# A fused graph, attention and expert kernel: projections with every fourth block sum, four pairs with base rows from DRAM, W1 by ScalarE's queue

## The diff under test

Five things change. The projections come after every fourth sum instead of every third, so they end at position 106 and not 81. Four pairs instead of three take base rows from DRAM. W1's eight loads are issued by ScalarE and not by SyncE. For the second-to-last pair the send, the wait for it, the fetches and the slots stand 4.5 to 7 positions earlier. VectorE's preparation of the spare rows (`spare_hot`) stands three positions ahead of TensorE's matmuls on it (`spare`), where both had one position.

```diff
-WAIT_PAIRS = 3
+WAIT_PAIRS = 4
...
-QKV_AT, QKV_STEP = 3, 3
+QKV_AT, QKV_STEP = 3, 4
 QKV_END = QKV_AT + QKV_STEP * NT + 3
 SLOT_STEP = 6
+SLOT_LAG, LAST_LAG = 36, 29
...
         for name, d in ROUTE:
+            d = {"send": 17.5, "landed": 22}.get(name, d) if p == PAIRS - 2 else d
             at.append((end + d, 1, name, p, 0))
...
-        pos = max(end + 36, pos)
+        pos = max(end + (SLOT_LAG if p != PAIRS - 2 else LAST_LAG), pos)
...
-                at.append((max(pos - 12, end + 29.5), 8, "fetch", k, 0))
+                at.append((max(pos - 12, end + (29.5 if p != PAIRS - 2 else 22.5)), 8, "fetch", k, 0))
...
-                at.append((end + 16 + 2 * e, 2, "spare", e, 0))
+                at.append((end + 16 + 2 * e, 2, "spare_hot", e, 0))
+                at.append((end + 19 + 2 * e, 2, "spare", e, 0))
...
         @block.sync
-                if name == "w1in":
-                    sp.wait_ge(kv_added, NT)
-                    for b in range(2):
-                        sp.wait_ge(q_stored[b], 16 * ((NT + 1 - b) // 2))
-                    load_w(0)
...
         @block.scalar
+                if name == "w1in":
+                    act.wait_ge(kv_added, NT)
+                    for b in range(2):
+                        act.wait_ge(q_stored[b], 16 * ((NT + 1 - b) // 2))
+                    for e in range(NE):
+                        act.dma_start(w1l[:, e, :, :].bitcast(F32), by_expert(W1, e)).then_inc(w_loaded[0], 16)
...
         @block.vector
-                if name == "spare":
+                if name == "spare_hot":
...
-                    if e == NE - 1:
-                        dve.wait_ge(other_mm, NE)
-                        dve.tensor_copy(spare_f[:, :], spare_p).then_inc(spare_set, 1)
+                if name == "spare" and p == NE - 1:
+                    dve.wait_ge(other_mm, NE)
+                    dve.tensor_copy(spare_f[:, :], spare_p).then_inc(spare_set, 1)
```

More of the change, by code:

```diff
@@ L583, in _ @@
             sp.wait_ge(slots_set, 1)
[L585 to L588, removed]
             def load_keep(t):
@@ L595, in _ @@
             load_keep(1)
-            load_w(1)
+            for e in range(NE):
+                sp.dma_start(w2l[:, e, :, :].bitcast(F32), by_expert(W2, e)).then_inc(w_loaded[1], 16)
             for name, p, q in plan:
```

## What the kernel has to compute

```python
xn = _layernorm(x)                                     # x: 3125 x 256
# gnn: 50000 edges
gathered = edge_val[:, None] * xn[edge_col]
support = segment_sum(gathered, edge_row, 3125)
g = relu(support @ weight)
# linear attention, 8 heads of 32, feature map elu + 1
q, k, v = fm(xn @ wq + bq), fm(xn @ wk + bk), xn @ wv + bv
kv = einsum('blhd,blhe->bhde', k, v)                   # over all nodes
out = einsum('blhd,bhde->blhe', q, kv) / (q . sum(k) + 1e-6)
x = x + g + (out @ wo + bo)
# experts: 8, two of them for each node
xn2 = layernorm(x) * gamma + beta
w = softmax(top_2(xn2 @ Wr + br))
y = sum_e w_e * (gelu(xn2 @ W1[e] + b1[e]) @ W2[e] + b2[e])
return x + y
```

## The kernel as it stood

| what | before |
|---|---|
| median of 3 runs | 1165.55 us (1164.7 to 1166.54) |
| profiled execution, its own time | 1163.52 us |
| its span in the trace | 1161.6 us |
| busy, TensorE matmul / VectorE / ScalarE / GpSimd | 853.8 / 666.8 / 235.5 / 622.4 us |
| gathers of table rows (L696), 450 | 465.4 us busy, 1034 ns each |
| sends of routed rows (L705), 50 | 63.3 us busy, 1267 ns each |
| adds to the output (L715), 56 | 91.2 us busy, 1628 ns each |
| projections: one tile of q, k, v each | 4.36 us, from about 252 to 362 us |
| W1's issues on SyncE (L588) | about 366 to 371.5 us |
| last gathered block's stretch ends | about 1015 us |

### Profiler output for the unedited kernel

The page is one execution under the profiler, slowest core; times in us unless marked ns, Lnnn a source line. Parts: engine busy times, 40 slices in busy tenths (PEclk is TensorE's granted clock), DMA queues, the critical chain, the costliest instruction groups (busy, mean ns, idle before and its releaser), DMA issues.

```text
span 1161.6 us, 14896 instructions
## 1 busy us (share of the span) xinstructions
PE 853.8 (74%) x4316; PEld 657.4 (57%) x4316; DVE 666.8 (57%) x1845; ACT 235.5 (20%) x550; POOL 622.4 (54%) x571
## 2 busy tenths in 40 slices
PE   1327765549997456689787869797878788768995
PEld 1215554539996345567565647475656565555774
DVE  6498999936765585465454545453636455552221
ACT  1113310014552120012111102021212111112442
POOL 0000000057877465477777777777777778741232
PEclk9999987669999676569788979797988969977998
DMA  5201121075557533244545454544445444433332
GB/s 154 70 9 32 35 86 40 1 226 152 132 137 216 175 103 91 68 126 105 131 118 124 113 127 108 122 110 114 128 115 131 109 130 107 124 59 84 46 56 36
DMA packets 81313, 120.56 MB, mean 104 GB/s; under 512 B 16593, under 2 KB 62272, under 8 KB 81236
## 3 DMA queue, kind: packets, MB, share of 16 engines
q0 software_dynamic: 36064, 72.86, 26.5%
q1 hardware_dynamic: 42340, 44.72, 12.6%
q10 hardware_dynamic: 2832, 2.03, 0.7%
HBM read 90.96 MB, written 28.55 MB: 103 GB/s over the span
## 4 chain that ended last, share of the span: by engine, by line
PE 40%; DMA 18%; DVE 17%; issue 11%; POOL 9%; ACT 2%; SPq 2%; POOLq 0%; DVEq 0%; ACTq 0%
PE bank L899 11%; DMA rows<-table,slot_col 7%; POOL rows L696 6%; DMA out<-y,x_blk 6%; PE bank L912 4%; DMA x_in<-in_x 3%; DVE fields L1135 3%; POOL out L715 3%; PE bank L909 2%; DVE seen L1084 2%; DVE hot_lane L1126 2%; PE bank L879 2%; DMA x<-base 2%; PE bank L1000 1%; PE bank L856 1%
## 5 line engine op out<-in xcount | busy, mean ns | idle before, releaser
L696 POOL DMA_INDIRECT rows<-table,slot_col x450 | 465.4, 1034 | 405.5 <-DVEq L1173 236.7
L899 PE MATMUL bank<-rows,onehot 128*125 128x256 f32 x900 | 301.1, 445 | 94.7 <-DMA rows<-table,slot_col 94.5
L899 PEld LDWEIGHTS bank<-rows,onehot 128*125 128x125 f32 x900 | 170.8, 216 | 142.0 <-DMA rows<-table,slot_col 105.5
L715 POOL DMA_INDIRECT out<-y,x_blk x56 | 91.2, 1628 | 102.4 <-DMA out<-y,x_blk 48.2
L1383 DVE TENSOR_TENSOR h_l<-bank,h_h 128x512 fp32r<-128x512 f32 x56 | 38.7, 691 | 130.8 <-ACT h_h L816 130.7
L705 POOL DMA_INDIRECT routed<-z,to_row x50 | 63.3, 1267 | 25.9 <-issue 23.8
L1188 DVE TENSOR_TENSOR onehot<-lane_row,slot_row 128x750 f32<-128x750 f32 x75 | 70.3, 937 | 9.3 <-PE bank L899 6.3
L1021 PE MATMUL bank<-w2h,h_h 128*128 x224 | 72.2, 322 | 0.0
L1190 DVE TENSOR_TENSOR onehot<-onehot,slot_w 128x750 f32<-128x750 f32 x75 | 70.6, 941 | 2.6
L1135 DVE TENSOR_TENSOR fields<-mask,vals 128x600 bf16<-128x600 bf16 x102 | 70.7, 764 | 0.0
L1380 DVE TENSOR_TENSOR x_l<-bank,x_h 128x256 fp32r<-128x256 f32 x56 | 23.4, 417 | 81.6 <-ACT x_h L806 81.6
(11 more groups left out here) (243 smaller groups left out, 1516.6 us busy)
## 6 DMA issues: line engine op xcount, KB each, us to landing
x_blk<-routed SPq DMA_DIRECT2D x56, 129.0 KB, 3.0
rows<-table,slot_col POOLq DMA_INDIRECT x450, 3.3
w2l<-in_L_ffn_W SPq DMA_DIRECT2D x8, 512.0 KB, 11.4
w1l<-in_L_ffn_W SPq DMA_DIRECT2D x8, 512.0 KB, 10.4
table<-g_out SPq DMA_DIRECT2D x25, 125.0 KB
extra<-zeros SPq DMA_DIRECT2D x8, 390.6 KB
x_keep<-in_x SPq DMA_DIRECT2D x25, 125.0 KB
extra_in<-extra SPq DMA_DIRECT2D x25, 125.0 KB
```

What stands on the lines that cost most here:

```text
L696: pool.indirect_dma_start(rows[:, x_ % RING, :], None, table, bass.IndirectOffsetOnAxis(ap=slot_col[:, x_ // C, x_ % C:x_ % C + 1], axis=0))\
L715: pool.indirect_dma_start(out, bass.IndirectOffsetOnAxis(ap=x_blk[:, k % XBUF, D + 1:ROW].bitcast(I32), axis=0), y[:, k % YBUF, :], None, ...
L899: pe.matmul(agg[t % 2][0:T, :], onehot[:, (i * parts_of(0) + part) % 2, x_ % PER_PAIR % PART, :], rows[:, x_ % RING, :], start=c == 0, sto ...
```

## Expected

GpSimd's queue was taken to bound the stretch where the change acts. W1's queue 12, spare split 12 and tail 2, less 2 for slower gathers, made 24 us: 1165.5 becomes 1142 us, range 1124 to 1161.

## Measured

Run time went down by 1.3%.

The changed kernel takes 1150.04 us (median of 4 runs, 1144.64 to 1152.62); the kernel before, run beside it, 1165.12 us (1159.18 to 1166.54). The ratio is 0.9874, 95% interval 0.9825 to 0.9923: faster by 1.3%. The profiled execution took 1152.62 us, its span is 1150.7 us (before: 1163.52 and 1161.6).

What follows compares the result with a forecast made beforehand.

Steps and rivals of the forecast that it cites:

- the spare split: Third GpSimd idle gap (460:500, 13.9 us): spare matmuls no longer wait for VectorE in lockstep, 10 to 12 us back.
- W1 through ScalarE's queue: First GpSimd idle gap (380:420, 17.2 us): base rows no longer wait behind W1 on SyncE's queue, about 12 us back.
- Projections at every fourth sum and the fourth pair: Projection stretch and first pairs: 25 more blocks done early, little gain by itself, loss near 2 us from slower gathers.
- The forecast of the stretch itself: Projection stretch: GpSimd bounds it at 1.41 us a gather; it ends about 30 us later with 25 more blocks done.
- a ring that is not full: Start of the pairs: TensorE begins them with GpSimd's ring of 12 blocks not full, hiding stalls of several us.
- a wait that the prediction said would stay: Middle GpSimd idle gap (420:460, 6.4 us): base rows stored and read again just after their sum, now for pair 3.
- The strongest way to the other side: Pressed pairs: a fourth pair costs 12.5 us idle, nothing won at W1, about 1175 us; slower had chance 0.13.
- The tail: End of the kernel: the last pair's first slot may come some 2 us earlier.
- The serial adds: End of the kernel: seventeen adds in series, each 3.82 us of transfer and a good 1 us of issue, stay.

## Looking back

### Why the prediction was right in its direction and range, and where its steps missed

The forecast was 1142 us in a range of 1124 to 1161; measured were 1150.0 us, against 1165.1 before. The direction and the range held. Of the forecast gain of 24 us two thirds came, and the parts of it come from other places than the forecast said.

**The main cause of the gain is the spare split**, VectorE's preparation of the spare rows placed ahead of TensorE's matmuls on them. TensorE's eight small groups of spare matmuls stood at the same place of the plan as the VectorE one-hots that they read. VectorE works through its own routing chain in order, so TensorE waited at nearly each of them and held the block sums queued behind; the ring of gathered blocks stayed full and GpSimd, which paces this stretch, stood. The change has VectorE three positions ahead. Alone on the kernel before, this part brought 1163.9 to 1146.0 us (ratio 0.9837, 0.9791 to 0.9882); the eight took 28 us instead of 41, and GpSimd's idle time between 460 and 500 us (the stretch less its busy time less 0.302 us for each of its instructions) went from 13.9 us to none. Taken out of the changed kernel it cost all of the gain (1164.0 us, ratio 1.0014). The prediction named this mechanism rightly and gave it 10 to 12 us; the term was under-sized, it is 14 us by the one run and 18 by the other.

**W1 through ScalarE's queue, forecast at 12 us, gave nothing that shows.** With W1 issued by SyncE again the changed kernel took 1149.7 us against 1150.0. This is the step that failed. The prediction took the first pair's base load as standing behind W1 in SyncE's queue (13.90 us) and did not ask what the other parts would put ahead of it. With the projections later, the load stands behind the store of tile 5 in SyncE's order; it was issued at 396.98 us, W1 from 391.25 us on, and it took 21.19 us. With W1 held back until the base rows had landed it took 9.08 us. So what made the load long is W1's 4 MB in flight, from whichever queue. The Trainium skill, DMA: Bandwidth & Descriptors, section "Issuing engines are not separate DMA queues", states that transfers started by different engines run on the same 16 DMA engines and interleave, so that a second issuing engine saves only issue time. By that rule the traces agree: the load landed 26.9 us after W1's first issue with W1 on the other queue, and 27.1 us after it with W1 in its own. GpSimd's idle time in 380 to 420 us did fall from 17.2 to 6.6 us, near the 12 us forecast, but that is a coincidence: with W1 on SyncE it was 6.8 us, and with the two constants (every fourth sum, fourth pair) alone on the kernel before 6.9 us. The later projections moved the stall on: the first attention result, at 387.20 us before, comes at 418.19 us.

With the constants put back in the changed kernel, the first add of an attention result came at 375.75 us, where the kernel before with the spare split alone had 384.26. There the load was issued at 362.81 us, before W1 began at 364.56. Order in time did it, and the other queue was what allowed the order. Even so GpSimd's idle time in 380 to 420 us fell by 6 us (15.4 to 9.2), half of the forecast. That kernel was at 1139.5 us, 6.5 us below the one with the split alone; the ratios' intervals (0.9763 to 0.9856 and 0.9791 to 0.9882) overlap, and 0.7 us of it are the tail's by the traces.

**Projections at every fourth sum and the fourth pair, forecast at nothing lost beyond 2 us and some stalls hidden, cost time.** Alone on the kernel before the two constants gave 1166.1 against 1162.9 us (ratio 1.0043, 1.0017 to 1.0070). Put back in the changed kernel they gave 1139.5 instead of 1150.0 us. In the changed kernel that is 10 us by the medians and 8 us by the ratios, whose intervals overlap slightly. The forecast of the stretch itself was near (1.41 us a gather, measured 1.39; 30 us later, measured 27, and 22 to 23 in the other traces with these constants). The rest of the step missed: it held that a ring that is not full hides stalls of several us, and it is the wait between the end of the projections and the first attention result that grew, from 360.24 to 387.20 us before (27 us) to 386.98 to 418.19 us (31 us), against 16 us (359.48 to 375.75 us) in the kernel with the constants put back. A ring of 12 blocks at 1.3 us holds 16 us, which does not hide that. Then four pairs are pressed together: GpSimd idles 17.1 us from 460 to 540 us, where it is saturated once the constants are put back. In that stretch the fourth pair's rows, stored and at once read again, take 10 us of the chain (481.70 to 491.91 us), a wait that the prediction said would stay. The strongest way to the other side that the prediction gave, a fourth pair with its own idle time of 12.5 us and nothing won at W1, was thus in part at work: nothing was won at W1, but alone on the kernel before the constants added 4.8 us of idle time and 3 us of time, and the spare split outweighed it. The 1175 us given for it do not come out of its figures: 1165.5 and 12.5 make 1178, and with the 12 us forecast for the split taken off it is 1166. How the cost of the constants divides between the late base load and the pressed pairs was not settled. Holding W1 back won 10 us by the medians but 4 us by the ratios, with intervals that overlap widely; it shortened the wait for the first attention result from 31 to 27 us, and the idle times (25.9 against 15.4 us) say that something is left.

**The tail** was forecast at 2 us and is 1.8 us by the traces: from the clearing of the fill rows to the end 118.3 us instead of 120.1. Over all traces it is 118.3 to 118.5 us in the five kernels with the earlier slots and 119.1 to 120.3 us in the three without, so 0.6 to 2 us. The serial adds stay: from the last one that stood long for its slot to the end it takes 82.8 us (from 1067.88 us) against 83.2 (from 1078.35 us). The chain of the changed kernel runs through TensorE's slots there, since the second-to-last add starts 0.1 us after its slot is done, but the adds are just as close behind one another as before. This was not run by itself.

In sum: 14 to 18 us from the split and 1 to 2 from the tail, nothing that shows from W1's queue, less what the constants take. That the total fell within the range is in part luck: a term forecast at 12 us that gave nothing and a cost that was not foreseen were partly made up by a split worth more than was given for it. The parts do not add up exactly, since the idle time that one leaves is what another can take. GpSimd's idle time in 380 to 540 us orders the kernels nearly as their times do: 45.0 us idle at 1166.1, 40.2 at about 1164, 33.1 at 1150.0, 24.5 at 1146.0 and 15.4 at 1139.5 us; only the one with W1 held back is off, 25.9 us idle at 1140.3. An idle time is that of one traced execution, which can lie some us from the median (1133.5 us where the median is 1139.5).

### What to carry to other kernels

Where several engines follow one plan in order, a small helper step whose producer and consumer share a position couples both engines' whole queues; put the producer a few positions ahead. When a stage is moved, write down the order of each queue again, DMA issues included: a load that used to go first may now stand behind a wait, and behind the bulk transfer that it has to share the DMA engines with. When a change has several parts, time one alone and one taken out; here one part carried more than the gain and another took a good part of it back.

### What the runs showed of the hardware that was not expected

A load of 250 KB from DRAM took 9.08 us without W1 in flight. Beside W1's 4 MB its length went by when it was issued, not by the queue: in the four kernels with the later projections and W1 ahead of it, it landed 26.9 to 27.2 us after W1's first issue, whether W1 came from the same issuing engine (13.68 and 13.79 us long, issued 13.4 us after W1's start) or from the other one (14.53 us, issued 12.4 us after it, and 21.19 us, issued 5.7 us after it). In the two kernels with the old constants and W1 ahead of it, it landed 21.8 and 22.3 us after W1's first issue. Why it is 27 us in the one order and 22 in the other was not looked into. Later in the changed kernel such a load took 6.29 us.

A gather by GpSimd beside the projections takes 1.41 us in the kernel before, against 1.28 us later in the same kernel (58.98/60 = 0.98 us busy and 0.30 us between, 540 to 640 us). Its busy time is 77.73/71 = 1.09 us beside the projections. In the changed kernel the difference is smaller, 78.19/72 = 1.09 against 62.97/62 = 1.02 us busy. What makes it longer was not looked into.
